# Rows owned by block and centred tile by tile, new phases for two tiles, and a new order of the last tile

## The chip, the cores and the metric

The kernel runs as one program on the 8 cores of one Trainium2 chip. Cores 2b and 2b+1 both compute batch element b up to the end of attention, and then each takes half of its 512 rows through the feed-forward part. Nothing passes between the cores. The metric is the time in microseconds (us) of the slowest core.

TensorE is PE in the profile (its weight loads PEld), VectorE is DVE, ScalarE is ACT, GpSimd is POOL and SyncE is SP.

## The reference

Four batch elements of 512 rows of width 512:

```
h[t]  = GRU(h[t-1], x[t])                      # h0 = cond, 512 steps one after another
a     = causal attention over h, 16 heads      # low-rank q and kv, rotary part
x1    = x + a
blk   = sums of x1 over 8 blocks of 64 rows    # then keys, score softmax, a mix of the 8 sums, Wo
x2    = layernorm(x1 + Wo(mix))                # the same 512-vector is added to every row
out   = x1 + down(silu(x2 up) * (x2 gate))     # ternary weights
```

## The kernel before, in words

**The loop.** The 512 steps of the recurrence run as a loop on PE, ACT and DVE. A step is a ring: PE multiplies the state by the recurrent weights (lines 428, 435, then 443 and 446), DVE transposes the r and z sums (L983, L984, L986) and reduces them (L977), ACT takes the tanh functions, DVE scans (L991, L997, L999) and writes the low part of the state (L1002), and PE starts the next step (L428).

**Work between the steps.** Each engine has a function `between(t)` that issues other work. PE issues it ahead of step t's matmuls, ACT and DVE behind their parts of step t. So a piece of work of step t stands on PE between the L446 of step t-1 and the L428 of step t, and on DVE between the L1002 and the next L983. For attention the rows are cut into tiles: tile 0 has 128 rows, tiles 1 to 6 have 64. A unit is one head in tile 0, and two heads in the others, so there are 16 + 6 x 8 = 64 units. `background()` (L85) gives each unit of tiles 0 to 5 its steps by hand: a first step, a `PACE` from unit to unit, and a phase for each part of its work. Its parts are `project_rope`, `project`, `copy_q`, `rotate` (L1067), `scores_latent` (L568), `scores_rope` (L576, L578), `row_max` (L1075), `exponent` (L843), `normalise` (L1081, L1083), `turn_probs` (L589), `copy_probs` (L865), `values` (L601), `copy_o` (with ACT's `output_high` L855, then DVE's L1088) and `output` (L616). After a tile's last unit come `add_attention` (L1095) and `sum_blocks` (L1129). Tile 0 has its units at steps 140, 143, ..., tile 5 at steps 460, 465, ..., 495, and both are done before step 512. `latent_at(t)` puts the next tile's low-rank projections into the 11 steps after a tile's end. DVE quantises the feed-forward weights in steps without other DVE work (`ternary`).

**The last tile.** Tile 6 needs the last state, so it follows the loop: latents (L466, L478), their root mean squares, and then eight units in a software pipeline. On PE, turn v does project_rope(v), project(v), turn_probs(v-2), output(v-3), scores(v), values(v-2). ACT does copy_q(v), copy_probs(v-2), exponent(v), output_high(v-2), and DVE rotate(v), row_max(v), copy_o(v-2), normalise(v). Where PE would wait, idle matmuls are issued for its clock (`warm`, L626).

**Mixing.** The keys and the projection of the eight block sums (L1352), sums over their width (L1368), softmax over 8, and the shift that all rows get. Beside it, DVE picks the core's 256 rows out of `x1_t` with a 0/1 factor (L1469, L1476). It takes the halves 0:256 and 256:512, since both cores of a pair run the same program. PE sums these rows over the width (L1375, 256 columns), DVE centres them (L1480) and adds the centred shift (L1507), and ACT squares (L1441). PE sums the squares (L1387), and the inverse root follows (L1510, L1544, L1513, L1393). `stay_warm` (L1360) issues idle matmuls at four places, `WARM_MIX`.

**Feed-forward.** 16 rounds of L1405 and L1413, back to back on PE, and four results out (L1536).

## Time and profile before

| what | value |
|---|---|
| time, median of 3 runs | 1579.9 us (1574.17 to 1587.63) |
| the profiled execution's own time | 1569.08 us |
| span of its slowest core (6) | 1567.5 us |
| spans of the 8 cores | 1559.8 to 1567.5 us |
| first and last step of the loop (L983), core 6 | 35.4 and 1443.7 us |
| first matmul of mixing (L1352) | 1499.55 us |
| first matmul of feed-forward (L1405) | 1518.10 us |

The loop takes 90% of the span, the last tile 3.6%, mixing 1.2% and feed-forward 3%. PE is called busy in 94% of the span, but within a step that is also time in which its matmuls end one behind another. All times of instructions below are those of core 6, in us from the start of its span.

### The profile page before, as it was taken

To read this page: it belongs to the slowest core of one execution; us is meant where nothing else is said; L and a number is where in the kernel's file an instruction comes from. 1 tells how busy PE (TensorE), PEld (TensorE's weight loads), DVE (VectorE), ACT (ScalarE), POOL (GpSimd) and SP (SyncE) were. 2 spreads that over 40 slices of the span, in tenths; PEclk is the share of its full clock that TensorE was granted. 3 is DMA by queue.
4 is the path that set the end of the run, shared out by engine and by line. 5 is a ranking of instruction groups with operands and counts; after the bars stand their busy time and mean duration, and the time that the engine had idled before them with its cause. 6 is when DMAs were issued, how large, how long until landed. Compare 5 with 4: busy or idle time off the path is not lost. (4 is left out here: it accounts for less than half of the span.)

```text
span 1567.5 us, 88973 instructions; the slowest of 8 cores (1559.8 to 1567.5 us)
## 1 busy us (share of the span) xinstructions
PE 1472.7 (94%) x38603; PEld 1146.9 (73%) x38603; DVE 1060.8 (68%) x5542; ACT 757.0 (48%) x4211; POOL 85.5 (5%) x159
## 2 busy tenths in 40 slices
PE   5999999999999999999999999999999999999998
PEld 4777776777777877777777776777777777777677
DVE  3566666777776777787777877766667666665443
ACT  4566655654444544444444444444445444444322
POOL 0000100001100000101110110000000000000000
PEclk9999998999999999999999999999999999999989
DMA  9212233421100000111111111000000000001300
GB/s 274 70 51 70 71 99 99 129 94 52 42 14 4 4 24 27 50 35 45 34 44 34 45 44 34 21 4 4 4 4 4 4 4 4 4 4 31 135 1 14
DMA packets 20935, 67.80 MB, mean 43 GB/s; under 512 B 4928, under 2 KB 7744, under 8 KB 20032
## 3 DMA queue, kind: packets, MB, share of 16 engines
q0 software_dynamic: 9984, 31.47, 6.9%
q1 hardware_dynamic: 10560, 30.65, 6.1%
q8 instruction: 302, 4.95, 1.3%
q14 instruction: 89, 0.73, 0.2%
HBM read 55.29 MB, written 6.82 MB: 40 GB/s over the span
## 5 line engine op out<-in xcount | busy, mean ns | idle before, releaser
L443 PEld LDWEIGHTS bank<-h_parts,late 128*128 128x128 f16 x8192 | 433.4, 96 | 117.6 <-issue 109.9
L443 PE MATMUL bank<-h_parts,late 128*128 128x2 f16 x8192 | 478.5, 165 | 1.3 <-issue 0.9
L446 PE MATMUL bank<-h_parts,late 128*128 128x4 f16 x8192 | 471.9, 165 | 0.0
L446 PEld LDWEIGHTS bank<-h_parts,late 128*128 128x128 f16 x8192 | 438.8, 96 | 0.0
L764 ACT ACTIVATE n_coef<-pre 128x4 f32<-128x4 f32 x512 | 106.9, 209 | 558.4 <-DVE pre L977 558.4
L428 PE MATMUL bank<-late,h_parts 128*2 128x256 f16 x8192 | 315.1, 272 | 63.1 <-DVE h_parts L997 57.1
L983 DVE STREAM_TRANSPOSE turn<-bank 128x128 f32<-128x128 f32 x512 | 162.0, 316 | 229.8 <-PE bank L435 225.3
L435 PE MATMUL bank<-late,h_parts 128*2 128x256 f16 x8192 | 316.8, 274 | 0.0
L428 PEld LDWEIGHTS bank<-late,h_parts 128*2 128x2 f16 x8192 | 150.4, 81 | 200.3 <-DVE h_parts L997 176.6
L435 PEld LDWEIGHTS bank<-late,h_parts 128*2 128x2 f16 x8192 | 195.1, 84 | 32.3 <-DVE h_parts L1002 1.0
L997 DVE TENSOR_TENSOR_SCAN h_parts<-h_coef,bank 128x32 f16<-128x32 f32 x512 | 112.8, 220 | 127.9 <-ACT bank L768 127.9
L977 DVE TENSOR_REDUCE pre<-turn 128x4 f32<-128x12 f32 x1024 | 160.5, 157 | 18.9
L766 ACT ACTIVATE h_coef<-pre 128x4 f32<-128x4 f32 x512 | 106.8, 209 | 75.7 <-DVE pre L977 1.2
L986 DVE STREAM_TRANSPOSE turn<-bank 128x64 f32<-128x64 f32 x512 | 122.9, 240 | 0.0
L777 ACT ACTIVATE bank<-h_full 128x8 f32<-128x8 f32 x511 | 90.1, 176 | 66.2 <-DVE h_full L999 60.8
L781 ACT ACTIVATE hist<-h_parts 128x8 f16<-128x8 f16 x512 | 120.1, 235 | 0.7 <-DVE h_parts L1002 0.7
L991 DVE TENSOR_TENSOR_SCAN n_sum<-n_coef,bank 128x24 f32<-128x24 f32 x512 | 104.2, 203 | 3.9 <-PE bank L446 1.7
L984 DVE STREAM_TRANSPOSE turn<-bank 128x64 f32<-128x64 f32 x512 | 106.1, 207 | 0.0
L1002 DVE TENSOR_TENSOR h_parts<-h_full,h_parts 128x4 f16<-128x4 f32 x512 | 91.1, 178 | 17.5
L790 ACT ACTIVATE turn<-late 128x8 f32<-128x8 f32 x512 | 102.7, 201 | 0.0
L999 DVE TENSOR_TENSOR_SCAN h_full<-h_coef,bank 128x32 f32<-128x32 f32 x512 | 99.7, 195 | 0.4
L768 ACT ACTIVATE bank<-n_sum 128x8 f32<-128x8 f32 x512 | 92.3, 180 | 2.3 <-DVE n_sum L991 1.7
(180 smaller groups left out, 1727.2 us busy)
## 6 DMA issues: line engine op xcount, KB each, us to landing
raw<-in_ffn POOLq DMA_DIRECT2D x96, 256.0 KB, 3.2
fold_in<-in_fold SPq DMA_DIRECT2D x16, 576.0 KB, 4.1
late<-tern_scratch SPq DMA_DIRECT2D x3, 2048.0 KB, 16.3
wqk_mem<-in_w_hh SPq DMA_DIRECT2D x4, 768.0 KB, 12.1
wvo_mem<-in_w_ih SPq DMA_DIRECT2D x4, 768.0 KB, 16.6
tern_scratch<-abs_out POOLq DMA_DIRECT2D x24, 128.0 KB, 2.4
tern_scratch<-tern_piece POOLq DMA_DIRECT2D x24, 128.0 KB, 2.3
w_rope_in<-in_w_rope SPq DMA_DIRECT2D x8, 192.0 KB, 4.4
```

The costliest lines, as they stand in the source:

```text
L428: pe.matmul(rz_bank[32 * j:32 * j + 2, 0:2 * P], h_parts[:, c, 6:8], w_low[:, c, j * 2 * P:j * 2 * P + 2 * P], start=(c == 0), stop=False, ...
L435: mm = pe.matmul(rz_bank[32 * j:32 * j + 2, 0:2 * P], h_parts[:, c, 4:6], w_high[:, c, j * 2 * P:j * 2 * P + 2 * P], start=False, stop=(c ...
L443: pe.matmul(n_terms[:, m, 1:5:2], w_low[:, c, RZ + m * P:RZ + m * P + P], h_parts[:, c, 6:7].to_broadcast([P, 2]), start=(m == 0 and c == ...
L446: mm = pe.matmul(n_terms[:, m, 1:5].rearrange("p (i s) -> p i s", i=2), w_high[:, c, RZ + m * P:RZ + m * P + P], h_parts[:, c, 4:6].unsque ...
L764: act.activation(n_coef[:, :, 3], pre[:, 0], ACT.Tanh, scale=0.5 / UP).then_inc(r_and_s, 1)
L766: act.activation(h_coef[:, :, 2], pre[:, 1], ACT.Tanh, scale=-0.5 / UP).then_inc(z_gate, 1)
L781: act.activation(hist[:, :, :, t].rearrange("p s c -> p c s"), h_parts[:, :, 4:6], ACT.Copy).then_inc(h_kept, 1)
L977: dve.tensor_reduce(pre[:, i], turn_sums[i], AX_X, ALU.add).then_inc(signal, 1)
L983: dve.transpose(turn[:, 0, :, 1:33], rz_bank[:, 0:P]).then_inc(turned, 1)
L984: dve.transpose(turn[:, 1, 0:C // 2, 1:33], rz_bank[:, P:P + HALF_P]).then_inc(turned, 1)
L986: dve.transpose(turn[:, 1, C // 2:, 1:33], rz_bank[:, P + HALF_P:2 * P]).then_inc(turned, 1)
L997: dve.tensor_tensor_scan(flat(h_parts[:]), flat(h_coef[:]), n_bank[:, 8 * C:16 * C], 0.0, ALU.mult, ALU.add).then_inc(h_done, 1)
```

## The change

A core now owns 32 rows of every block of 64, and no longer one half of the sequence. `x_own` and `x_mid` are the first and the second 32 rows of every block, as strided views of `x1_t` itself. `pick_rows` leaves the core's own rows in `x_own`. `row_means` lets PE sum them over the width, and `centre_rows` puts the centred rows over `x_mid`. For tiles 0 to 4 this stands in the loop, 2 and 4 steps after `sum_blocks` is due less one (output + 2 and output + 4). For tile 5 it is put among the units of the last tile, and for the last block of 64 it stays in mixing. In mixing, ACT squares straight from `x_mid` with the shift as its bias. Tile 0 has new phases and no special ones at its end. Tile 5 gets the pace and the phases of the other 64-row tiles, so that its last unit's `values` and `output` fall behind the loop. The last tile's units get a new order on three engines. The idle matmuls go from 8, 4, 14, 6 and 4, 8 and 4, 24, 8, 6 to 14, 6 and 8 and 20, 8, 6. The host puts the rows back in order.

```diff
-PHASES = {P: dict(project_rope=0, project=1, copy_q=1, rotate=1, scores_latent=3, scores_rope=3, row_max=3, exponent=4,
-                  normalise=4, turn_probs=6, copy_probs=6, values=8, copy_o=8, output=11),
+PACE = {P: 3, HALF_P: 6}
+PHASES = {P: dict(project_rope=1, project=1, copy_q=1, rotate=2, scores_latent=6, scores_rope=6, row_max=6, exponent=7,
+                  normalise=7, turn_probs=9, copy_probs=9, values=11, copy_o=11, output=14),
           HALF_P: dict(project_rope=1, project=2, copy_q=2, rotate=1, scores_latent=4, scores_rope=5, row_max=5,
-                       exponent=6, normalise=6, turn_probs=8, copy_probs=8, values=12, copy_o=12, output=15),
-          "last": dict(project_rope=2, project=2, copy_q=2, rotate=3, scores_latent=4, scores_rope=5, row_max=5,
-                       exponent=6, normalise=6, turn_probs=8, copy_probs=8, values=11, copy_o=11, output=13)}
-AT_END = {P: {2: dict(output=14), 1: dict(values=11, copy_o=11, output=14)},
-          HALF_P: {2: dict(output=14), 1: dict(values=14, copy_o=14, output=17)}, "last": {}}
+                       exponent=6, normalise=6, turn_probs=8, copy_probs=8, values=12, copy_o=12, output=15)}
+AT_END = {P: {}, HALF_P: {2: dict(output=14), 1: dict(values=14, copy_o=14, output=17)}}
 WARM = 4
-WARM_LATENTS = (8, 4, 14, 6)
-WARM_DRAIN = (4, 8)
-WARM_MIX = (4, 24, 8, 6)
+WARM_LATENTS = (14, 6)
...
     for g, (q, _) in enumerate(UNITS[:FIRST[-1]]):
-        pace = "last" if q == len(TILES) - 2 else TILES[q][1]
+        pace = TILES[q][1]
         if g == FIRST[q]:
             at = max(at, sum(TILES[q]) + FIRST_UNIT)
-        phases = {**PHASES[pace], **AT_END[pace].get(FIRST[q + 1] - g, {})}
+        before_last = q == len(TILES) - 2
+        phases = {**PHASES[pace], **({} if before_last else AT_END[pace].get(FIRST[q + 1] - g, {}))}
         for name, phase in phases.items():
             parts.setdefault(at + phase, []).append((name, g))
         if g + 1 in FIRST:
             parts.setdefault(at + phases["output"], []).append(("add_attention", g))
             parts.setdefault(at + phases["output"] + 1, []).append(("sum_blocks", g))
+            parts.setdefault(at + phases["output"] + 2, []).append(("pick_rows", g))
+            parts.setdefault(at + phases["output"] + 4, []).append(("centre_rows", g))
...
+                                                     "centre_rows")}
...
+        x_halves = x1_t[:].rearrange("p c (n h s) -> p c n h s", h=HALVES, s=OWN)
...
-                    pe.wait_ge(x1_done, q)
+                    pe.wait_ge(rows_centred, q)
...
+            def row_means(q):
+                blocks = slice(TILES[q][0] // BLK, sum(TILES[q]) // BLK)
+                pe.wait_ge(rows_picked, blocks.stop)
+                for c in range(C):
+                    mm = pe.matmul(y_bank[:, 0:TILES[q][1] // HALVES], ones[:], x_own[:, c, blocks], start=(c == 0),
+                                   stop=(c == C - 1))
+                mm.then_inc(row_mean_mm, 1)
...
+                    elif name == "centre_rows":
+                        row_means(UNITS[g][0])
...
             pe.wait_ge(turned, 3 * T)
-            warm(WARM_LATENTS[0])
+            values(FIRST[-1] - 1)
             for m in range(QC):
                 latent_q(last, m)
             for i in range(2):
                 latent_kv(last, i)
-            warm(WARM_LATENTS[1])
+            output(FIRST[-1] - 1)
             spread_keys(last)
             square_sums(last)
-            warm(WARM_LATENTS[2])
+            warm(WARM_LATENTS[0])
             spread_rms(last)
-            warm(WARM_LATENTS[3])
+            warm(WARM_LATENTS[1])
             value_rows(last)
-            for v in range(FIRST[-1], NU + 2):
-                if v < NU:
-                    if rope_leads(v):
-                        project_rope(v)
-                    project(v)
-                if FIRST[-1] <= v - 2:
-                    turn_probs(v - 2)
-                if FIRST[-1] <= v - 3:
-                    output(v - 3)
-                if v < NU:
-                    scores_latent(v)
-                    scores_rope(v)
-                if FIRST[-1] <= v - 2:
+            first = FIRST[-1]
+            def projections(g):
+                if rope_leads(g):
+                    project_rope(g)
+                project(g)
+            projections(first)
+            for v in range(first, NU):
+                scores_latent(v)
+                scores_rope(v)
+                if v >= first + 2:
                     values(v - 2)
-            warm(WARM_DRAIN[0])
+                if v + 1 < NU:
+                    projections(v + 1)
+                    if v >= first + 1:
+                        turn_probs(v - 1)
+                    if v == first + 1:
+                        row_means(last - 1)
+                    if v >= first + 2:
+                        output(v - 2)
+            turn_probs(NU - 2)
+            turn_probs(NU - 1)
+            values(NU - 2)
+            output(NU - 3)
+            values(NU - 1)
+            output(NU - 2)
             output(NU - 1)
-            warm(WARM_DRAIN[1])
+            warm(WARM_DRAIN)
...
+            output_high(FIRST[-1] - 1)
             for i in range(2):
...
-                if v < NU:
-                    copy_q(v)
-                if FIRST[-1] <= v - 2:
-                    copy_probs(v - 2)
-                if v < NU:
-                    exponent(v)
-                if FIRST[-1] <= v - 2:
-                    output_high(v - 2)
+            first = FIRST[-1]
+            copy_q(first)
+            for v in range(first, NU):
+                if v + 1 < NU:
+                    if v >= first + 2:
+                        output_high(v - 2)
+                    copy_q(v + 1)
+                exponent(v)
+                if v >= first + 1:
+                    copy_probs(v - 1)
+            output_high(NU - 3)
+            copy_probs(NU - 1)
+            output_high(NU - 2)
+            output_high(NU - 1)
...
                         dve.tensor_reduce(block_t[:, :, n:n + 1], x1_t[:, :, n * BLK:n * BLK + BLK], AX_X, ALU.add
                                           ).then_inc(blocks_summed, 1)
+            def pick_rows(q):
+                blocks = slice(TILES[q][0] // BLK, sum(TILES[q]) // BLK)
+                if q == 0:
+                    dve.wait_ge(ld_small, 16 * N_SMALL)
+                for n in range(blocks.start, blocks.stop):
+                    dve.wait_ge(blocks_summed, n + 1)
+                    dve.tensor_scalar(x_mid[:, :, n], x_mid[:, :, n], small["half_pick"][:, 1:2], None, ALU.mult
+                                      ).then_inc(half_picked, 1)
+                    dve.wait_ge(half_picked, n + 1)
+                    dve.scalar_tensor_tensor(x_own[:, :, n], x_own[:, :, n], small["half_pick"][:, 0:1], x_mid[:, :, n],
+                                             ALU.mult, ALU.add).then_inc(rows_picked, 1)
+            def centre_rows(q):
+                blocks = slice(TILES[q][0] // BLK, sum(TILES[q]) // BLK)
+                means = y_bank[:, 0:TILES[q][1] // HALVES].rearrange("p (n s) -> p n s", s=OWN)
+                dve.wait_ge(row_mean_mm, q + 1)
+                for c in range(C):
+                    centred = dve.scalar_tensor_tensor(x_mid[:, c, blocks], means, -1.0 / D, x_own[:, c, blocks], ALU.mult,
+                                                       ALU.add)
...
+            copy_o(FIRST[-1] - 1)
             for i in range(3):
...
             rms_on_diagonal(last)
             scale_latents(last)
...
-                    rotate(v)
-                    row_max(v)
-                if FIRST[-1] <= v - 2:
-                    copy_o(v - 2)
-                if v < NU:
-                    normalise(v)
+            first = FIRST[-1]
+            rotate(first)
+            for v in range(first, NU):
+                row_max(v)
+                if v + 1 < NU:
+                    if v >= first + 2:
+                        copy_o(v - 2)
+                    rotate(v + 1)
+                normalise(v)
+                if v == first:
+                    sum_blocks(last - 1)
+                    pick_rows(last - 1)
+                elif v == first + 1:
+                    centre_rows(last - 1)
+            copy_o(NU - 3)
+            copy_o(NU - 2)
+            copy_o(NU - 1)
...
             mm.then_inc(sums_mm, 1)
...
             pe.wait_ge(own_done, 2)
             for c in range(C):
-                mm = pe.matmul(mean_bank[:, 0:TO], ones[:], x_own[:, c, :], start=(c == 0), stop=(c == C - 1))
...
             for c in range(C):
-                act.wait_ge(xc_done, C + c + 1)
-                act.activation(xc_sq[:, c, :], xc[:, c, :], ACT.Square).then_inc(sq_done, 1)
+                if c == 0:
+                    act.wait_ge(shift_done, 1)
+                    act.wait_ge(last_centred, 1)
+                act.activation(by_block(xc_sq[:, c]), x_mid[:, c], ACT.Square, bias=centred_shift[:, c:c + 1]
+                               ).then_inc(sq_done, 1)
...
-            dve.tensor_scalar(x_own[:], x1_t[:, :, 0:TO], half_pick[:, 0:1], None, ALU.mult).then_inc(own_done, 1)
+            dve.tensor_scalar(x_mid[:, :, NBLK - 1], x_mid[:, :, NBLK - 1], half_pick[:, 1:2], None, ALU.mult
+                              ).then_inc(own_done, 1)
+            dve.wait_ge(own_done, 1)
...
             dve.wait_ge(mean_mm, 1)
             dve.wait_ge(own_done, 2)
             for c in range(C):
...
-            step(dve.tensor_scalar(centred_shift[:], shift_t[:], stat[:, 2:3], None, ALU.mult))
-            dve.wait_ge(xc_done, C)
+            dve.tensor_scalar(centred_shift[:], shift_t[:], stat[:, 2:3], None, ALU.mult).then_inc(shift_done, 1)
+            dve.wait_ge(shift_done, 1)
+            dve.wait_ge(last_centred, 1)
             for c in range(C):
-                dve.tensor_scalar(xc[:, c, :], xc[:, c, :], centred_shift[:, c:c + 1], None, ALU.add
+                dve.tensor_scalar(by_block(xc[:, c]), x_mid[:, c], centred_shift[:, c:c + 1], None, ALU.add
```

Not shown: the semaphores, PE's call of `row_means` where `centre_rows` is due, the first `output` of a tile now waiting for `rows_centred` in place of `x1_done`, the last block's pick and centring in mixing (the same instructions on 32 rows), and the result lines, which read `x_own` block by block.

## Rows read from the trace of the kernel before

**Rows 1.** One line's instructions: L983, in tile 0's and in tile 5's steps.
```profile
L983 DVE STREAM_TRANSPOSE turn<-bank x54: 316/317/318, 419.4 to 568.0; 128x128 f32<-128x128 f32 x54
L983 DVE STREAM_TRANSPOSE turn<-bank x53: 307/317/318, 1297.2 to 1443.7; 128x128 f32<-128x128 f32 x53
```

**Rows 2.** Timeline, a quiet step. Start, duration, engine, line, operation, [idle before].
```profile
1300.62 0.17 PE L446 MATMUL bank<-h_parts,late 128*128 128x4 f16 x1
...
1301.55 0.28 PE L428 MATMUL bank<-late,h_parts 128*2 128x256 f16 x4 [0.24 <-DVE h_parts L997]
...
1299.95 0.32 DVE L983 STREAM_TRANSPOSE turn<-bank 128x128 f32<-128x128 f32 x1 [0.83 <-PE bank L435]
...
1301.64 0.18 DVE L1002 TENSOR_TENSOR h_parts<-h_full,h_parts 128x4 f16<-128x4 f32 x1
1302.65 0.32 DVE L983 STREAM_TRANSPOSE turn<-bank 128x128 f32<-128x128 f32 x1 [0.83 <-PE bank L435]
```

**Rows 3.** Timeline of PE and DVE, a full step of tile 0.
```profile
450.59 0.83 PE L616 MATMUL bank<-parts_mem,wvo_mem 128*128 128x128 f16 x12
451.26 0.44 PE L601 MATMUL bank<-fold_in,x_t 128*128 128x128 f32 x2
451.63 0.39 PE L428 MATMUL bank<-late,h_parts 128*2 128x256 f16 x8
...
452.21 0.60 DVE L1067 TENSOR_TENSOR q_rot<-bank,rope_q 64x128 f32<-64x128 f32 x2
452.85 0.32 DVE L983 STREAM_TRANSPOSE turn<-bank 128x128 f32<-128x128 f32 x1
```

**Rows 4.** Timeline of PE and DVE, tile 5: `values` and what DVE does after it.
```profile
1327.90 1.33 PE L601 MATMUL bank<-fold_in,x_t 128*128 128x128 f32 x8
1329.16 0.28 PE L428 MATMUL bank<-late,h_parts 128*2 128x256 f16 x4
...
1332.03 0.28 DVE L1088 TENSOR_TENSOR parts_mem<-bank,parts_mem 128x128 f16<-128x128 f32 x1
```

**Rows 5.** Timeline of DVE: the step in which `pick_rows` of tile 0 is put.
```profile
594.72 0.66 DVE L1049 SCALAR_TENSOR_TENSOR q_lat<-x_t,ln_q,bank 128x64 f32<-128x64 f32 x3
595.46 0.32 DVE L983 STREAM_TRANSPOSE turn<-bank 128x128 f32<-128x128 f32 x1
```

**Rows 6.** Timeline of PE: the last tile, its front, middle and drain.
```profile
1458.57 1.12 PE L568 MATMUL bank<-x_t,q_t 128*128 128x512 f32 x2 [0.98 <-ACT q_t L835]
...
1468.21 1.10 PE L568 MATMUL bank<-x_t,q_t 128*128 128x512 f32 x2
...
1473.08 0.68 PE L568 MATMUL bank<-x_t,q_t 128*128 128x512 f32 x1
...
1491.87 0.87 PE L616 MATMUL bank<-parts_mem,wvo_mem 128*128 128x64 f16 x24 [0.76 <-DVE parts_mem L1088]
```

**Rows 7.** Timeline of PE, DVE and ACT: mixing.
```profile
1502.01 1.87 PE L1368 MATMUL bank<-key_terms,ones 128*128 128x16 f32 x8
...
1504.52 3.61 PE L1375 MATMUL bank<-x_own,ones 128*128 128x256 f32 x8
1507.94 0.99 PE L1380 MATMUL bank<-proj_t,ones 128*128 128x8 f32 x8
1508.78 2.78 PE L1360 MATMUL bank<-mix_key 128*128 128x256 f16 x24
1512.18 1.95 PE L1387 MATMUL bank<-ones,xc_sq 128*128 128x1 f32 x16 [0.62 <-ACT xc_sq L1441]
...
1511.06 0.23 DVE L1504 TENSOR_SCALAR centred_shift<-shift_t,stat 128x4 f32<-128x4 f32 x1
...
1501.34 1.27 DVE L1476 SCALAR_TENSOR_TENSOR x_own<-x_t,half_pick,x_own 128x1024 f32<-128x1024 f32 x1
```

**Rows 8.** Stretches of core 6: length, busy PE PEld DVE ACT POOL, PEclk, DMA.
```profile
1504.50:1508.00 3.50, 3.50 (x11) 2.78 (x10) 0.00 (x0) 0.00 (x0) 1.30 (x1) 0.50 0.00 0
...
1518.50:1522.00 3.50, 3.49 (x16) 1.81 (x17) 1.67 (x5) 1.94 (x3) 0.00 (x0) 0.55 0.02 5
```

More of the change, by code:

```diff
@@ L28 @@
 NBLK, BLK = 8, T // 8
+OWN = BLK // HALVES
 QSCALE = float(1.0 / np.sqrt(DN + DR))
@@ L677, in _ @@
             for at, parts in parts_at.items():
-                if any(name in ("project", "scores_latent", "scores_rope", "values", "output") for name, _ in parts):
+                if any(name in ("project", "scores_latent", "scores_rope", "values", "output", "centre_rows") for name, _ in parts):
                     busy.add(at)
@@ L1233, in _ @@
             mean_squares(last)
+            add_attention(last - 1)
             rms_on_diagonal(last)
@@ L1647 @@
                                   core_ids=list(range(NCORES)))
-    return np.stack([r["out_0"].transpose(2, 1, 0) for r in result.results]).reshape(B, T, D)
+    rows = np.stack([r["out_0"].transpose(2, 1, 0) for r in result.results]).reshape(B, HALVES, NBLK, OWN, D)
+    return rows.transpose(0, 2, 1, 3, 4).reshape(B, T, D)
```

60 lines of the change are left out of this document (35 added, 25 removed).

## The prediction

> **What bounds the kernel now.** I took the two frames from the table above. The profiled execution took 1569.1 us for a span of 1567.5. The median of the runs shown, 1579.9, lies 0.7% above it. My sum is made against the profiled execution and carried over by the ratio.
>
> Next I took the starts of L983, one per step, since their distances are the lengths of the steps. A quiet step is 2.70 us [rows 2]. A ring with no background in its way can't be made shorter by this change, so the loop can gain only what its steps lose above 2.70. In tile 0's stretch 53 steps take 148.6 us, which is 5.5 more than 53 x 2.70. In tile 5's stretch 52 steps take 146.5, 6.1 more than 52 x 2.70 [rows 1].
>
> The timeline of one step shows what there is to spare. PE is free from the last L446 (1300.62, with its issue until 1300.65) to L428 at 1301.55, so 0.90 us. DVE is free from L1002 (1301.64, with 0.10 to the next issue) to L983 at 1302.65, so 0.9 us. Background that is longer pushes the ring back by its excess [rows 2]. The two excesses don't add up: PE's lies ahead of DVE's in the same interval, and the longer one counts. A step that DVE has made long also gives PE that much more room in the next one.
>
> Then the last tile. In the middle PE has no idle time, and 4.87 us a unit (1468.21 to 1473.08) is its own work. Idle time stands only at the front (0.98 and others) and in the drain (0.76 the longest) [rows 6]. In mixing the timeline shows a chain, with PE at 1.2 GHz, a granted clock of 0.50, from 1504.5 to 1508 [rows 7, 8].
>
> **Tile 0.** Old phases put project_rope (every second unit) behind turn and scores, and rotate beside normalise. rotate of an odd head then ends at 452.81, so that L983 comes at 452.85 and the step is 2.96 long. In the same step PE's output and values (0.67 + 0.37 from 450.59) set L428 0.13 late [rows 3]. New phases put rotate beside copy_o: 0.28 [rows 4] + 0.60 = 0.88 against 0.9, so about nothing. project_rope goes beside project: 18 matmuls of 128 columns at (451.26 - 450.59)/12 = 0.056 are 1.0 us against 0.90, so 0.1, or 0.17 if they take 0.06. Per six steps: twice 0.13, one 0.13, and nothing else, so 0.4 against the old 0.13 + 0.13 + 0.13 + 0.27 = 0.66. Over eight pairs and the start, with two stray losses of 0.24 left in, the stretch has some 3.2 in place of 5.5: a gain of **2.3**. At its end, step 193 now holds output and values beside 24 latent matmuls of 64 columns (about 0.029 each, half of 0.056): 0.67 + 0.37 + 0.69 = 1.73 against 0.90, a loss of **0.85**.
>
> **Tile 5.** values of 8 pieces takes 1.26 from 1327.90 and costs 0.36 [rows 4]. It stays in the loop for seven units of eight: 2.5 against 2.9. The old rest of 6.1, some 3.2, is DVE's copy_o and normalise behind it (0.11, seven times) and output beside turn_probs (0.25, seven times) with small change. At pace 6 output has a step of its own. turn_probs stands beside project, about 0.12 eight times. That makes 5.0 in all, a gain of **1.1**.
>
> **The picks in the loop.** Two DVE instructions on 4 x 32 elements for each block of 64, six blocks in tiles 0 to 4. They stand behind L1049, which ends at 595.38 with L983 at 595.46: 0.08 to spare at most [rows 5]. By the nearest size, 128 elements, one is 0.28 [rows 4]. The first has one tensor operand less, I take 0.2, and 0.04 for the wait. A block costs 0.42, less the overlap with L1049: 0.35 for tiles 1 to 4, 0.75 for tile 0 with two blocks, so a loss of **2.1**. From below I bound a block at 0.15, from above at 2.0, the two whole passes over 1024 elements of the old kernel, of which L1476 was 1.27 [rows 7]. 128 elements are far nearer the former.
>
> **Row sums and centring in the loop.** Eight passes of PE per tile (4 products in fp32). L1380 has passes of 0.12 with few columns [rows 7], so 0.95, behind a transpose of 0.2. That is 0.25 over PE's room. But DVE's 0.35 of the pick comes one interval earlier and gives PE that much. I take **0.2** in all five tiles, 0 to 1.3 as bounds. The four centring instructions end within DVE's 0.9, at 0.17 each.
>
> **The last tile.** values and output of unit 55 replace idle matmuls. They wait for nothing late, but output's 24 matmuls take 0.71 where the 4 idle ones had 0.52: **+0.2**. At the front, copy_q(1) waited behind exponent(0) and rotate(1) behind normalise(0). The new order puts them ahead. copy_q can start at 1457.6, so scores(1) go from 1458.57 to 1457.95, and their rotary part no longer waits. Followed through with the durations of the rows, the fourth unit's scores start at 1466.6 in place of 1468.21, the 0.45 for the row means of tile 5 included. From there 4.87 a unit stays. In the drain PE does turn(6), turn(7), values(6), output(5), values(7), output(6), output(7). It waits 0.95 for normalise(7) and hardly elsewhere, and ends 1.0 earlier against its start than before. Sum **-2.6**. If the old idle time came back at another place, it would be -1.0. If nothing waited, -3.5.
>
> **Mixing.** The two large picks vanish, but were hidden. L1375 with 256 columns, 3.6 us, becomes eight passes like L1368's, 1.75 at 1.2 GHz [rows 7]. The idle block of 4 goes too. So the projection's sums end about 1507.7 (old places, 1508.9 before), but DVE no longer centres 256 columns, and score and exp are done by then. From the sums to the shift there are 1.1 left, so the shift is there 2.7 earlier than 1511.29. ACT squares at once, without the first xc piece (0.4). But the 20 idle matmuls stand ahead of L1387: at 0.116 each, partly at the low clock, they end at 1510.0 (old places), and L1387 starts there instead of 1512.18. A gain of 2.2 to 3.1, depending on which ends last: I take **-2.5**. The squares of strided rows cost the same by assumption. The rest of mixing is unchanged.
>
> **Sum.** -2.3 + 0.85 - 1.1 + 2.1 + 0.2 (loop, about -0.2) + 0.2 - 2.6 - 2.5 = -5.1. 1569.1 becomes 1564.0, and 1579.9 x 1564.0/1569.1 = **1574.8**.
>
> **Rivals.**
> First, the clock takes mixing's gain back. L1375's 3.6 us were the heavy work of the low stretch, and the idle matmuls behind it ran at 2.4 GHz, 0.116 each. With less of it, PE could stay at 1.2 GHz. The 20 idle matmuls then take 0.213 each, 4.3 us, and stand ahead of L1387, and its 16 passes take 3.3: mixing is 0.5 longer instead of 2.5 shorter. The total is -2, 1578. Against it: 20 idle matmuls of 256 columns follow at once. Chance 0.17. The Trainium skill (TensorE: Matmul & The Clock Gate, HAM oscillation) says that idle gaps throw PE back to the low clock. The trace agrees as far as it goes: it has 0.50 in this stage, which has such gaps, and full clock in the gapless middle of the last tile.
>
> Second, the clock favours the kernel. On core 6 the first 3.5 us of feed-forward ran at a granted 0.50 to 0.55 [rows 8], 1.75 us lost, and other cores lost none there. With that gone and mixing at its best, -9: 1571. Chance 0.15.
>
> Third, slower: DVE's picks. It decides above 0.42 + 5.1/6 = 1.3 us a block: then six blocks eat the whole gain. At 2.0 a block the loop is 9.5 longer, total +4.4: 1584. It would also hold the ring if picks of 32-element runs were slow. Against it: 128 elements in 0.28. Chance 0.08.
>
> Fourth, the change does nothing on the whole, since the new waits in the last tile come to as much as the old: -2.5, 1577. Chance 0.12.
>
> **How the numbers follow.** The forecast itself, 1574.8 within 1571.5 and 1578, has 0.48. The rivals' times lie between 1571 and 1584. The bounds of the unknown costs (picks, row sums, drain, clock) add up to 4 to 6 either way, and a median of few runs that spread from 1574 to 1588 moves by some us. So the range is 1566 to 1583. One per cent is 16 us, about what a measurement of this kernel can tell from no change. No case reaches 16 us by its own terms. Faster by more than 1% has 0.07, slower 0.04, within 1% 0.89.
>
> **What would show it.** Right: quiet steps still 2.70; tile 0's stretch near 146.5; one step of about 3.5 near step 193; steps with picks near 3.0; L568 to L568 still 4.87 in the last tile, the first gap of 0.98 gone; L1387 some 5 us earlier against the loop's end. Wrong: a loop longer or shorter by over 2 us, units of the last tile above 4.9, or idle matmuls at a granted 0.50 right ahead of L1387.

## The result and the profile after

| | before | after |
|---|---|---|
| time, median of 11 runs each, beside each other | 1571.6 us | 1567.1 us |
| ratio of times, 95% interval | | 0.9956 (0.9935 to 0.9977) |
| the same on another chip, 23 and 12 runs | 1569.9 us | 1566.8 us |
| ratio there | | 0.9964 (0.9948 to 0.9980) |
| the profiled execution's own time | 1569.1 us | 1567.3 us |
| spans of the 8 cores in it | 1559.8 to 1567.5 us | 1555.1 to 1565.7 us |
| median span of a core, second chip | 1562.6 us (168 spans) | 1557.1 us (80 spans) |

The change makes the kernel about 0.4% faster, which is within one per cent. The ratios leave out executions in which a whole die ran at a lower clock, and the row of best4 further down is read from cores 0 to 3 for the same reason. The metric is the slowest of eight cores, so two readings are kept apart here: what a core gains, and which core ends last.

The page of the slowest core, 4, and the spans and mean clocks of some cores:

```profile
span 1565.7 us, 89045 instructions; the slowest of 8 cores (1555.1 to 1565.7 us)
...
PEclk9699999999999999999999999999999999999979
```

```profile
core 0: 1558.6 us, clock 0.994
...
core 4: 1565.7 us, clock 0.986
...
core 6: 1555.1 us, clock 0.994
```

Core 4 is 10.6 us longer than core 6 with the same program. The second digit of PEclk is a 6 and the last but one a 7: it lost time in two places, near the start of the loop and in mixing. Both are read below.

**The loop.** The starts of the ring's transpose (now L1023, L983 before), core 4:

```profile
L1023 DVE STREAM_TRANSPOSE turn<-bank x54: 316/317/318, 421.5 to 568.0; 128x128 f32<-128x128 f32 x54
L1023 DVE STREAM_TRANSPOSE turn<-bank x53: 306/317/318, 1299.5 to 1444.8; 128x128 f32<-128x128 f32 x53
```

Against [rows 1], tile 0's 53 steps take 146.5 us instead of 148.6, and tile 5's 52 steps 145.3 instead of 146.5. A quiet step is still 2.70. The rest of this text gives a stretch of the loop by its excess over 2.70 us a step, with the median core taken for each step, and other stages by their length on the median core. The first step is that between the first two transposes.

| stretch | before | after |
|---|---|---|
| steps 140 to 192, tile 0 | 5.47 | 3.40 |
| steps 193 to 203, its end | 0.46 | 2.24 |
| steps 204 to 459, tiles 1 to 4 | 7.83 | 8.31 |
| steps 460 to 511, tile 5 | 6.06 | 4.94 |
| loop's end to mixing | 55.81 | 53.22 |
| mixing | 18.5 | 16.2 |
| feed-forward | 48.7 | 48.7 |

Most cores agree within 0.1 on these. Mixing spreads (17.1 to 18.6 us before, 15.8 to 18.9 after), feed-forward took 49.4 to 49.6 on three cores before, and a core that meets a lower clock in the loop stands out. The table is of one execution of each kernel. In a second trace of the changed kernel (after_same, below) the loop's rows are the same within 0.05, but mixing takes 17.4. The timeline of DVE, core 4, shows the picks (L1179, L1182): first the step with two blocks of tile 0, which answers to [rows 5], then one of tile 1.

```profile
595.58 0.66 DVE L1089 SCALAR_TENSOR_TENSOR q_lat<-x_t,ln_q,bank 128x64 f32<-128x64 f32 x3
596.15 0.28 DVE L1179 TENSOR_SCALAR x_t<-x_t,half_pick 128x128 f32<-128x128 f32 x1
596.47 0.35 DVE L1182 SCALAR_TENSOR_TENSOR x_t<-x_t,half_pick 128x128 f32<-128x128 f32 x1
596.74 0.28 DVE L1179 TENSOR_SCALAR x_t<-x_t,half_pick 128x128 f32<-128x128 f32 x1
597.06 0.35 DVE L1182 SCALAR_TENSOR_TENSOR x_t<-x_t,half_pick 128x128 f32<-128x128 f32 x1
597.33 0.31 DVE L1023 STREAM_TRANSPOSE turn<-bank 128x128 f32<-128x128 f32 x1
...
768.57 0.32 DVE L1023 STREAM_TRANSPOSE turn<-bank 128x128 f32<-128x128 f32 x1 [0.70 <-PE bank L445]
...
771.10 0.28 DVE L1179 TENSOR_SCALAR x_t<-x_t,half_pick 128x128 f32<-128x128 f32 x1
771.42 0.35 DVE L1182 SCALAR_TENSOR_TENSOR x_t<-x_t,half_pick 128x128 f32<-128x128 f32 x1
771.69 0.31 DVE L1023 STREAM_TRANSPOSE turn<-bank 128x128 f32<-128x128 f32 x1
774.29 0.32 DVE L1023 STREAM_TRANSPOSE turn<-bank 128x128 f32<-128x128 f32 x1 [0.57 <-PE bank L445]
```

A block takes 0.59 us (596.15 to 596.74, 771.10 to 771.69), and the ring's transpose starts the moment the last pick lets it: no idle time stands before L1023. That step is 3.12 long, the next one 2.60. Three of the four tiles have this; the step of tile 2 (330) is 3.37.

**A wait that went away.** Before, step 291 took 3.7 to 3.9 us on every core. DVE, core 0 of the kernel before:

```profile
833.26 0.48 DVE L1108 SCALAR_TENSOR_TENSOR abs_out<-raw,limits,abs_out 128x256 f16<-128x256 f32 x1
835.10 0.35 DVE L1120 TENSOR_SCALAR abs_out<-raw,limits 128x256 f16<-128x256 f32 x1 [1.36 <-DMA raw<-in_ffn]
```

A piece of the quantising had a step in which its input had not landed, and it held the ring for 1.36 us. The transfer itself took no longer than others (3.25 us from issue to landing), but POOL issued it late. POOL, core 0 before, and the same transfer on core 0 after:

```profile
828.64 0.54 POOL L1262 DMA_DIRECT2D tern_scratch<-tern_piece  x1 [12.50 <-DVE tern_piece L1108]
831.76 0.55 POOL L1256 DMA_DIRECT2D raw<-in_ffn  x1 [2.58 <-issue]
...
851.74 0.55 POOL L1334 DMA_DIRECT2D raw<-in_ffn  x1 [2.58 <-issue]
```

The gap of 2.58 us, in which POOL waits for nothing that the profile shows, stands ahead of the same transfer in both kernels. What it is was not tried. Before, DVE needed this piece two steps after the step that let POOL issue it (290 after 288). The pieces stand in steps without other work for DVE, and new phases and picks changed which steps these are: now it is five steps (300 after 295), and step 291 takes 2.70. This is worth 0.88 with the short step behind it, it is an effect of the change, and it was no term of the forecast.

**The last tile.** Timeline of PE, core 4, to be laid beside [rows 6] (L578 was L568, L599 was L589, L637 are the row sums):

```profile
1459.12 1.13 PE L578 MATMUL bank<-x_t,q_t 128*128 128x512 f32 x2 [0.37 <-ACT q_t L869]
...
1462.32 0.98 PE L637 MATMUL bank<-x_t,ones 128*128 128x32 f32 x8
1463.13 1.10 PE L578 MATMUL bank<-x_t,q_t 128*128 128x512 f32 x2
...
1467.89 1.10 PE L578 MATMUL bank<-x_t,q_t 128*128 128x512 f32 x2
...
1472.65 1.10 PE L578 MATMUL bank<-x_t,q_t 128*128 128x512 f32 x2
...
1491.32 0.66 PE L599 MATMUL bank<-ident,fold_in 128*128 128x128 f32 x4 [0.99 <-DVE fold_in L1123]
```

The loop ends at 1444.84 here and at 1443.73 before. So the second unit's scores start 14.28 behind it instead of 14.84, the fourth unit's 23.05 instead of 24.48, and from there a unit takes 4.76 instead of 4.87. The gap of 0.98 has become 0.37, and the one of 0.99 in the drain is new. The row sums of tile 5 delay the next scores by 0.81 (1462.32 to 1463.13).

**Mixing.** PE and ACT, core 4, and the same on core 0. L1455 are the row sums of the last block (L1375 with 256 columns before), L1460 was L1380, L1441 are the idle matmuls, L1467 was L1387, and L1485 is feed-forward:

```profile
1501.98 1.89 PE L1455 MATMUL bank<-x_t,ones 128*128 128x32 f32 x8
...
1503.68 1.85 PE L1460 MATMUL bank<-proj_t,ones 128*128 128x8 f32 x8
...
1505.39 4.43 PE L1441 MATMUL bank<-mix_key 128*128 128x256 f16 x20
...
1506.83 1.71 ACT L1523 ACTIVATE xc_sq<-x_t,centred_shift 128x256 f32<-128x256 f32 x4 [1.67 <-DVE centred_shift L1585]
...
1509.61 3.41 PE L1467 MATMUL bank<-ones,xc_sq 128*128 128x1 f32 x16
...
1516.99 1.02 PE L1485 MATMUL bank<-x_hi,late 128*128 128x256 f16 x3
```

```profile
1497.06 1.25 PE L1455 MATMUL bank<-x_t,ones 128*128 128x32 f32 x8
...
1499.83 4.43 PE L1441 MATMUL bank<-mix_key 128*128 128x256 f16 x20
...
1501.27 1.71 ACT L1523 ACTIVATE xc_sq<-x_t,centred_shift 128x256 f32<-128x256 f32 x4 [1.31 <-DVE centred_shift L1585]
...
1504.05 2.11 PE L1467 MATMUL bank<-ones,xc_sq 128*128 128x1 f32 x16
...
1509.86 0.70 PE L1485 MATMUL bank<-x_hi,late 128*128 128x256 f16 x2
```

On both cores the 20 idle matmuls take 4.43, 0.22 each, and so they do on six of the eight. They stand ahead of L1467, though ACT begins its squares 1.4 us after their start. On core 0 the clock is back soon after L1467 has begun (2.11 long, and 5.81 from its start to that of L1485), on core 4 it is not (3.41 and 7.38). The stretches of core 4 (length, busy time of PE, PEld, DVE, ACT and POOL, PEclk, DMA):

```profile
47.00:70.00 23.00, 23.00 (x414) 16.31 (x411) 9.31 (x54) 9.31 (x51) 1.61 (x3) 0.50 0.12 36
1501.00:1517.00 16.00, 16.00 (x75) 13.15 (x74) 4.87 (x23) 2.76 (x8) 2.33 (x2) 0.50 0.00 1
```

In the first of them the ring itself runs at 1.2 GHz. Its steps, core 4:

```profile
54.80 0.32 DVE L1023 STREAM_TRANSPOSE turn<-bank 128x128 f32<-128x128 f32 x1 [1.89 <-PE bank L445]
58.61 0.32 DVE L1023 STREAM_TRANSPOSE turn<-bank 128x128 f32<-128x128 f32 x1 [1.89 <-PE bank L445]
```

A step takes 3.81 us, 1.11 more than at full clock, and there are seven or so in a row: 8 us. Core 2 loses 6 us in the same way, the others at most a step. The kernel before has such stretches too, on cores 2 and 3 near the loop's start and on core 6 from step 81.

### The profile page after: what moved, and what is told of

It is laid out like the page before. It is cut to its first block and busy times, and to the rows that moved or that the text cites. A ratio compares the mean times of both kernels' runs of the same rounds, so it can differ in the third digit from the quotient of the medians.

```text
span 1565.7 us, 89045 instructions; the slowest of 8 cores (1555.1 to 1565.7 us)
## 1 busy us (share of the span) xinstructions
PE 1478.0 (94%) x38619; PEld 1155.2 (74%) x38619; DVE 1065.8 (68%) x5580; ACT 756.7 (48%) x4211; POOL 85.4 (5%) x159
## 3 DMA queue, kind: packets, MB, share of 16 engines
q8 instruction: 302, 4.95, 1.3%
## 5 line engine op out<-in xcount | busy, mean ns | idle before, releaser
L1023 DVE STREAM_TRANSPOSE turn<-bank 128x128 f32<-128x128 f32 x512 | 162.1, 317 | 228.7 <-PE bank L445 224.9
L1017 DVE TENSOR_REDUCE pre<-turn 128x4 f32<-128x12 f32 x1024 | 160.7, 157 | 18.9
## 6 DMA issues: line engine op xcount, KB each, us to landing
wvo_mem<-in_w_ih SPq DMA_DIRECT2D x4, 768.0 KB, 16.2
```

The source lines that it names most:

```text
L1017: dve.tensor_reduce(pre[:, i], turn_sums[i], AX_X, ALU.add).then_inc(signal, 1)
L1023: dve.transpose(turn[:, 0, :, 1:33], rz_bank[:, 0:P]).then_inc(turned, 1)
```

## The experiments

The theory is that the forecast's terms are right one by one, and that a core's gain of 5 to 6 us reaches the slowest core less what the clock takes. Its rivals were that the new order of the last tile or the picks do something else than they were costed at, and that the idle matmuls decide mixing. The stages are those of the median core of each kernel, as above, in one execution. The changed kernel has 3.40, 2.24, 8.31, 4.94, 53.22 and 16.2 in these columns. The last columns are the median span of a core over all executions and, where the kernel was timed in rounds, the ratio to the kernel before.

| kernel | tile 0 | its end | tiles 1-4 | tile 5 | to mixing | mixing | core | ratio |
|---|---|---|---|---|---|---|---|---|
| t0_old | 5.47 | 1.38 | 7.70 | 4.95 | 53.22 | 17.6 | 1556.7 | |
| last_old | 3.40 | 2.25 | 8.3 | 4.95 | 57.97 | 17.6 | 1562.6 | |
| mix_all | 3.40 | 1.33 | 6.79 | 5.25 | 52.49 | 17.4 | 1555.6 | 0.9978 (0.9955 to 1.0001) |
| warm0 | 3.40 | 2.25 | 8.3 | 4.95 | 53.22 | 16.0 | 1556.6 | |
| warm40 | 3.40 | 2.25 | 8.3 | 4.95 | 53.22 | 18.1 | 1558.3 | |
| pick_later | 3.40 | 1.84 | 7.2 | 5.05 | 53.22 | 16.6 | 1555.9 | |
| best1 | 3.4 | 2.7 to 8.4 | | | 53.2 | | 1560.4 | 0.9994 (0.9978 to 1.0010) |
| best2 | 3.4 | 3.3 to 7.9 | | | 52.5 | | 1558.4 | 0.9973 (0.9955 to 0.9991) |
| best3 | 3.40 | 0.75 or 2.1 | 6.8 | 5.23 | 52.49 | 18.3 | 1555.6 | 0.9937 (0.9917 to 0.9957) |
| best4 | 3.4 | 1.27 | 7.1 | 5.0 | 53.22 | 17.4 | 1556.1 | 0.9963 (0.9936 to 0.9991) |

**t0_old**: the old phases of tile 0, with its special ones at the end, in the changed kernel.

```diff
-PHASES = {P: dict(project_rope=1, project=1, copy_q=1, rotate=2, scores_latent=6, ..., values=11, copy_o=11, output=14),
+PHASES = {P: dict(project_rope=0, project=1, copy_q=1, rotate=1, scores_latent=3, ..., values=8, copy_o=8, output=11),
-AT_END = {P: {}, HALF_P: ...
+AT_END = {P: {2: dict(output=14), 1: dict(values=11, copy_o=11, output=14)}, HALF_P: ...
```

> The changed kernel with the old phases of tile 0 and their special end; all else stays. Theory A (steps lose what PE or DVE exceeds its room of 0.90 us by): the 53 steps of tile 0's stretch take 2.1 us more than in the changed kernel (5.5 in place of 3.4 above 2.70 each), and the step 193 of 3.53 us goes back to 2.70, so the loop is 1.2 us longer; last tile (53.2 us from the last step to mixing) and mixing are unchanged. Rival: the time came from elsewhere in the loop (code or DMA placement), then the stretch stays near 3.4.

Measured: tile 0 takes 5.47 as before the change, its end 1.38 instead of 2.24. The phases are worth 2.07 in their own stretch, and they cost 0.86 at its end. The expectation left out a third effect: tiles 1 to 4 take 7.70 instead of 8.31. Step 330 goes from 3.37 to 3.12, step 339 from 2.94 to 2.70 and step 219 from 2.88 to 2.75, on the median core. The phases of tile 0 move the pieces of the quantising there too, but why these steps grow was not tried. Over the whole stretch from step 140 on, the new phases are thus worth 0.6 and not 1.2. Mixing takes 17.6 with the same instructions, which is a matter of the clock (see warm0).

**last_old**: the old order of the last tile's units on PE, ACT and DVE. Row sums, picks and centring of tile 5 stay in the last tile.

```diff
-            projections(first)
-            for v in range(first, NU):
-                scores_latent(v)
...
+            for v in range(FIRST[-1], NU + 2):
+                if v < NU:
+                    if rope_leads(v):
+                        project_rope(v)
+                    project(v)
+                if FIRST[-1] <= v - 2:
+                    turn_probs(v - 2)
+                if v == FIRST[-1] + 2:
+                    row_means(last - 1)
...
```

> The changed kernel with the old order of the last tile's units on all three engines, with 4 idle matmuls ahead of the last output as before; the values and output of the unit before it stay behind the loop, and tile 5's row sums and centring stay in the pipeline. Theory A (the reorder removes waits at both ends): from the last step to mixing 55.8 to 56.5 us in place of 53.2, 2.6 or more longer, with PE idle some 1.0, 0.5 and 0.3 us ahead of the second and third units' scores again. Rival (the gain is that of the idle matmuls taken out): 53.2 to 54.

Measured: 57.97 us from the loop's end to mixing, 4.75 more than after the change and 2.2 more than in the kernel before. PE's waits on core 2 (line waited for, us, times, longest):

```profile
PE bank L578 <- ACT q_t L858: 1.3, 2, 1.0
PE bank L586 <- DVE q_rot L1091: 1.3, 1, 1.3
PE bank L626 <- DVE parts_mem L1112: 1.2, 3, 0.8
PE bank L626 <- DVE x_t L1175: 1.0, 1, 1.0
```

The expectation was 1.5 to 2.2 us too low. The row sums take 0.8 of PE (as above), `output` waits 1.0 for DVE's centring (L1175), and the rotary scores wait 1.3 for the rotation (L1091), 0.5 in the kernel before. So the old order was not only slower by what it idled. It had no room for the new work, which the new order takes in without such a wait.

**mix_all**: all picks, row sums and centring stand in mixing, over 1024 elements and 256 columns, as strided views. Nothing of them is in the loop.

```diff
-            parts.setdefault(at + phases["output"] + 2, []).append(("pick_rows", g))
-            parts.setdefault(at + phases["output"] + 4, []).append(("centre_rows", g))
...
-                    if v == first + 1:
-                        row_means(last - 1)
...
-            dve.tensor_scalar(x_mid[:, :, NBLK - 1], x_mid[:, :, NBLK - 1], half_pick[:, 1:2], None, ALU.mult
+            dve.tensor_scalar(x_mid, x_mid, half_pick[:, 1:2], None, ALU.mult
```

> The changed kernel with all picking, row sums and centring back in mixing, on the same strided rows (one instruction pair over 1024 elements, sums over 256 columns), nothing of it in the loop. Theory A: the loop gains what the picks cost there, 1.0 us in tile 0 and 0.42 in each of tiles 1 to 4, less 0.1 given back in the next step, 2.2 in all, and the last tile gains 0.45 of row sums; mixing loses 1.5 to 2.2 us, since the 256-column sums take 3.6 us at 1.2 GHz again. Net against the changed kernel -1 to 0 us: owning rows by block pays for nothing. Rival (owning rows by block carries the gain): mixing 4 us longer and the time 2 or more us above the changed kernel.

Measured: the loop gives back 0.91 at tile 0's end and 1.52 in tiles 1 to 4, the last tile 0.73, and tile 5 takes 0.3 more. Mixing takes 17.4, 1.2 more than in the first trace of the changed kernel and as much as in the second. A core ends about 1.5 us earlier than in the changed kernel, on another chip. So moving the ownership into the loop doesn't pay: it costs 2.4 there (0.3 less with tile 5) and 0.7 in the last tile, for at most 1.2 in mixing. The ratio as such can't tell the two kernels apart.

**warm0** and **warm40**: `WARM_MIX[0]` is 0 or 40 instead of 20.

```diff
-WARM_MIX = (20, 8, 6)
+WARM_MIX = (0, 8, 6)
```

> The changed kernel without the 20 idle matmuls ahead of the sums of squares. Theory A (they stand in the way): PE starts the sums of squares when the first square is there, about 2 us (at 1.2 GHz up to 3 us) earlier after the projection's sums, but the clock stays at 0.50 for longer, so that the sums of squares take 3.4 us in place of 1.9; from mixing to feed-forward 15.5 to 17 us on most cores, about what it is. Rival (they are what brings the clock back in time for feed-forward): feed-forward starts earlier but runs its first 3 to 7 us at 0.50, and takes 50 to 52 us in place of 48.7.

> The changed kernel with 40 idle matmuls ahead of the sums of squares in place of 20. Theory A (they stand in the way, in program order): 20 more passes take 2.1 us at full clock and up to 4.2 at 1.2 GHz, so from mixing to feed-forward 18.5 to 20.5 us in place of 15.8 to 18.9. Rival (the engine reaches full clock sooner and gains it back): 16 to 17.5.

Measured: mixing takes 16.0 (15.6 to 17.1) with none and 18.0 or 19.3 with forty, against 16.2 with twenty in the first trace. With none, L1467 waits for the squares, not for idle matmuls, but its 16 passes then run at 1.2 GHz. PE on core 3 of warm0:

```profile
1499.75 3.57 PE L1467 MATMUL bank<-ones,xc_sq 128*128 128x1 f32 x16 [1.84 <-ACT xc_sq L1523]
```

But the 16.2 is not what twenty take as a rule. Seven kernels here have the same mixing as the changed one (it itself twice, t0_old, last_old, pick_later, best1, best4). Of their 52 cores 20 take up to 16.4 us, 27 take 17.2 to 17.6, and 5 over 18.8: the median is 17.4. None of the eight cores of warm0 is above 17.1. So the twenty seem to cost about a microsecond and bring nothing that shows, though warm0 is a single execution, and forty stand in the way.

**pick_later**: picks three, and centring five steps after `output`.

```diff
-            parts.setdefault(at + phases["output"] + 2, []).append(("pick_rows", g))
-            parts.setdefault(at + phases["output"] + 4, []).append(("centre_rows", g))
+            parts.setdefault(at + phases["output"] + 3, []).append(("pick_rows", g))
+            parts.setdefault(at + phases["output"] + 5, []).append(("centre_rows", g))
```

> The changed kernel with pick_rows one step later (behind query_low, 0.35 us of DVE, in place of scale_latents, 0.85) and row sums and centring one step later too, so that the row sums have a step without the transpose. Theory A: in tiles 1 to 4 picks fit into DVE's room, and the steps of 3.12 us go back to 2.70 (-0.42 each, +0.1 each for the room that they had given); tile 0's step of 3.70 becomes 3.3. The 256 steps from 204 to 460 lose 7.0 us above 2.70 each in place of 8.3, the 11 steps before them 1.9 in place of 2.24. Rival (the two instructions per block cost the ring something wherever they stand): both stay within 0.2 of what they were.

Measured: 1.4 us less in the loop, 0.4 at tile 0's end and 1.1 in tiles 1 to 4, less 0.1 in tile 5. At tile 0 the picks now stand behind an instruction that holds DVE for 0.27 (L1095) instead of a group that holds it for 0.76 (L1086 and three of L1089), and the same holds in the other tiles. The price of a pick is set by what it is put behind.

**best1** and **best2**: pick_later and mix_all, each with three changes at tile 0's end, meant to take the 0.83 of step 193 away.

```diff
-AT_END = {P: {}, HALF_P: ...
+AT_END = {P: {3: dict(output=13), 2: dict(output=13), 1: dict(values=12, copy_o=12, output=14)}, HALF_P: ...
```

> Picks and row sums one step later as in the run pick_later, and tile 0's last three units with phases of their own (output of the third and second last a step earlier, values of the last a step later), so that no step holds output, values and latents. Theory A: step 193 falls from 3.53 to 2.9, the 11 steps from 193 lose 1.2 above 2.70 each in place of 2.24, loop 2.0 us shorter than in the changed kernel on every core. The ratio to the kernel before 0.994 to 0.996.

> All picking, row sums and centring in mixing as in the run mix_all, and the same phases at tile 0's end. Theory A: the 11 steps from 193 lose 0.6 in place of 1.32 above 2.70 each, all else as in mix_all, so 0.7 us below mix_all and 2.5 us below the changed kernel on a core in the same state of the clock. The ratio to the kernel before 0.993 to 0.997. Rival: the 256-column row sums at 1.2 GHz in mixing cost more than the loop gains, and it is not faster than the changed kernel.

Measured: a miss. Step 193 shrinks to 2.89, but step 198 grows to 4.3 to 5.9. Timeline, core 5 of best2, and the stretch behind it:

```profile
576.01 0.28 DVE L1123 TENSOR_TENSOR parts_mem<-bank,parts_mem 128x128 f16<-128x128 f32 x1
...
576.44 0.77 PE L501 MATMUL bank<-ones,lat_sq 128*64 128x1 f32 x6 [1.36 <-DVE parts_mem L1123]
...
580.13 0.32 DVE L1018 STREAM_TRANSPOSE turn<-bank 128x128 f32<-128x128 f32 x1 [3.84 <-PE bank L442]
```

```profile
584.17:592.42 8.25, 8.25 (x145) 5.48 (x145) 4.66 (x24) 2.37 (x14) 0.00 (x0) 0.50 0.01 3
```

PE's next sums of squares (L501) wait for the bank that DVE's `copy_o` (L1123) reads. Given to the step before, `copy_o` comes behind the ring's last scan, PE idles 1.36 us with the ring's matmuls queued behind. The granted clock is 0.50 from 576.1, before that gap has ended, until 593.2. The two together cost up to 7 us. The Trainium skill (TensorE: Matmul & The Clock Gate, HAM oscillation) says that idle gaps throw PE back to the low clock; here the fall stands at the end of the gap.

**best3** and **best4**: the same without the part for the last unit.

```diff
-AT_END = {P: {}, HALF_P: ...
+AT_END = {P: {3: dict(output=13), 2: dict(output=13)}, HALF_P: ...
```

> The kernel with all owning of rows in the mixing, and the outputs of units 13 and 14 of tile 0 given 13 steps after their projections in place of 14; unit 15's values and copy_o stay where they are. The theory that the stall near step 198 (4.3 to 5.9 us) came from copy_o(15), moved ahead of the sum of squares of unit 16, expects no such stall: step 198 near 2.8, steps 193 to 204 together 0.6 to 1.4 us above 2.70 each (1.3 with all owning in the mixing and nothing else changed, 3.3 to 7.9 with copy_o moved too). The rival, that any earlier output there makes the stall, expects 3 us or more in those steps. Against the kernel before: ratio 0.994 to 0.998.

> The changed kernel with the picks three and the centring five steps after the output, and the same two outputs at 13. The theory expects steps 193 to 204 at 1.2 to 1.9 us above 2.70 each (1.84 without the earlier outputs), no step 198 above 3.0, mixing as in the changed kernel (near 16.2 us), and a ratio of 0.993 to 0.997 against the kernel before; the rival expects 3 us or more in those steps.

Measured: step 198 is 2.86, steps 193 to 203 have 0.75 (best3) and 1.27 (best4) over 2.70 each. So the moved `copy_o` is shown to be the cause of the stall. On four cores of best3 step 197 took 4.0 to 4.1, 1.3 more, with the clock at 0.50, and it fell there with no gap of PE over 0.5 us ahead of it on the two of these cores where this was read. So the clock can fall at that place without the stall. Why it does on some cores only is open.

**The changed kernel and best3 once more**, on one chip.

> The changed kernel as it is, beside the next one on one chip. The sum of the per-core terms (about -5.9 us of 1569) expects a ratio of 0.9955 to 0.9970 against the kernel before. The rival, that the carrying over to the median of three runs was right and the kernels differ by less, expects 0.998 or more. The clock near the start of the loop should again be at 0.50 on one or two of eight cores, and mixing should last 15.8 to 16.4 us on most cores and over 17.3 on some.

> All owning of rows in the mixing, and the outputs of units 13 and 14 of tile 0 a step earlier, once more, beside the changed kernel on one chip. By the spans per core it stands about 2.1 to 3.4 us below the changed kernel in the loop and the last tile and 1.5 to 2 above it in the mixing, so 0.5 to 2 us faster: ratio 0.9940 to 0.9965 against the kernel before, and within 0.001 to 0.002 of the changed kernel's. The rival, that its 0.9937 was its true size and it beats the changed kernel by more than can be put down to chance, expects a ratio at least 0.0025 below the changed kernel's.

Measured: ratios of 0.9964 (0.9948 to 0.9980) and 0.9964 (0.9935 to 0.9993), medians of 1566.8 and 1562.2. The median span of a core is 1557.1 and 1554.1, against 1562.6 before. The two readings of best3 differ, since one of its executions at 1581.8 weighs on the ratio. Its cores are 3 us shorter and its median is 4.7 us lower, but that it beats the changed kernel is not shown by the intervals. For the changed kernel the expectation of mixing missed: only three of its cores take 16.2 to 16.4 us, four 17.2 to 17.6, and one 18.9.

## Why the prediction was right or wrong

| term | forecast | measured |
|---|---|---|
| tile 0 | -2.3 | -2.07 |
| `output` and `values` beside the latents, step 193 | +0.85 | +0.83 |
| picks and row sums in the loop | +2.3 | +2.4 |
| tile 5 | -1.1 | -1.12 |
| the DMA wait of step 291 | none | -0.88 |
| last tile, front and drain | -2.4 | -2.59 |
| mixing, the median core | -2.5 | -2.2, in the second trace -1.1 |
| sum | -5.1 | -5.6, or -4.5 |
| median span of a core | | -5.5 |

The size of the change was forecast well: -5.1, with -4.5 to -5.6 by its terms and -5.5 by the spans. Part of that is luck. The forecast gave 2.5 for mixing, where 1.1 is nearer to what most executions show, and it had nothing for the wait of step 291. The terms of the loop aren't independent either: t0_old shows that of the 2.07 of tile 0 and the 2.4 of the picks 0.6 in tiles 1 to 4 goes away with the old phases.

The time was missed: 1574.8 against 1567.1. That is inside the range of 1566 to 1583, but below the 1571.5 to 1578 of the forecast itself. **The step that failed is the carrying over**: "The median of the runs shown, 1579.9, lies 0.7% above it. My sum is made against the profiled execution and carried over by the ratio." Those three runs were no fair sample. Of 75 other executions of the kernel before, the median is 1569.1, the profiled execution's own time, and only ten reach 1579.9. Made against 1569.1 the sum gives 1564.0, and against the 1571.6 of the runs beside the changed kernel 1566.5. As recorded, the forecast lies above what the kernel before takes.

Point by point:

**Picks.** A block was put at 0.42 and takes 0.59, the two instructions 0.28 and 0.35. That step missed by 0.17. It stayed small since more of it than I thought lies in time that DVE had free: 0.33 net in three of tiles 1 to 4 (3.12 and 2.60 for two steps of 2.70), 0.58 in tile 2, 0.91 at tile 0.
**The last tile.** The front came nearly as followed through: the fourth unit's scores 1.43 earlier against the loop's end, forecast 1.6. The row means of tile 5 in it were put at 0.45 and take 0.81. "From there 4.87 a unit stays" was wrong: it is 4.76, 0.4 over the units that follow. The drain was 0.7 shorter, not 1.0.

**Mixing.** L1467 starts 10.3 us into mixing on core 0, forecast 10.45, before 12.6. The price of 0.116 for an idle matmul was wrong: twenty took 4.43 on six cores, and 3.58 and 3.99 on the two others. On core 0 L1467 came in time all the same, since L1449 ran at 2.4 GHz there (1.04, against 1.87 in [rows 7]) and PE reached the idle ones sooner. On core 7 L1449 takes 1.87, L1467 starts 11.8 into mixing, and mixing lasts 17.6. The forecast itself had named idle matmuls at a granted 0.50 right ahead of L1387 as a sign of being wrong, and they came: 0.22 each is 1.2 GHz. So the mechanism of this term failed in part, and its size hung on the clock of the sums ahead.

**The first rival happened on one core.** It said 4.3 us for the 20 idle matmuls, 3.3 for L1387's passes, and mixing 0.5 longer. Core 4 has 4.43, 3.41 and 18.93 in all, 0.4 more than before. Core 4 is the slowest core, so it is this core that the profiled time shows. That is why the profiled executions differ by 1.8 us while the median core gains 5.5. As a case for all cores it fell: in this execution five of eight have 15.8 to 16.4, two 17.3 and 17.6. But it was not far off: in half of the 52 cores above mixing gains 0.9 to 1.3, and in 5 it is longer than before.

**The third rival** asked for 1.3 us a block, and it takes 0.59. **The second** (a clock that favours) and **the fourth** (nothing in the last tile) fell too: the median core gains 5.5 and not 9, and last_old shows what the new order holds. The second had also misread its row. Feed-forward lasts 49.4 on core 6 before, so the low clock lost 0.7 there and not 1.75, and cores 3 and 4 lost as much; after it is 48.7 to 48.8 on all eight.

## What to carry to other kernels

A sum of local terms can come out about right and the forecast still miss by its base: make it against the execution whose trace was read, and ask of a median of three how far it is from it. Small work put into a ring costs what it exceeds the free time of its engine in that step, so look for the step with the most room, and first for a step that other work has already made short. A stage whose length hangs on the clock takes more than one trace to read: one execution said 16.2 us for mixing, and the next 17.4. Where an edit moves the producer of a shared bank, list who waits for it on the in-order queue before giving it a new place.

## What the runs showed that I had not expected

A core's clock can halve in the ring itself. Stretches of steps of 3.81 us, at a granted 0.50 and with PE busy throughout (23.00 of 23 us on core 4), come on some cores of most kernels here, often near the loop's start, and cost 8 us where there are seven in a row. With the clock in mixing they decide which core is last.

Near the loop's start something stands ahead of them. PE, core 4 after:

```profile
44.46 0.18 PE L456 MATMUL bank<-h_parts,late 128*128 128x4 f16 x1 [1.05 <-issue]
```

On 27 of the 112 cores in the 14 traces here PE stops once for 0.7 to 1.9 us at this place, some 10 us after the first step, and the profile shows nothing that it waits for. On 16 of the 27 the granted clock then falls to 0.50 within the next few steps, and on none of the other 85 does it fall there. So the gap goes before the fall, but does not always bring it. What stops PE is open, and so is the stretch of core 6 of the kernel before, which began at step 81.

Mixing with the same program takes from 15.0 to 19.0 us, and the cores differ in the granted clock. On core 4 of best3's second run (best3_same) it stayed at 2.4 GHz through all sums, and fell only later:

```profile
1488.87 1.97 PE L1447 MATMUL bank<-x_t,ones 128*128 128x256 f32 x8
...
1491.49 2.35 PE L1433 MATMUL bank<-mix_key 128*128 128x256 f16 x20
1494.60 1.95 PE L1459 MATMUL bank<-ones,xc_sq 128*128 128x1 f32 x16 [0.76 <-ACT xc_sq L1515]
...
1500.52 1.39 PE L1477 MATMUL bank<-x_hi,late 128*128 128x256 f16 x4
```

There the 20 idle matmuls end before the squares are ready, as the forecast had it. On twelve of the 16 cores of best3 and best3_same the same L1447 takes 3.76. What makes the clock stay on one core and fall on its neighbour was not found.

The strided views (32 of every 64 elements) cost DVE nothing: L1589's four passes over them take 1.14, as L1507's over contiguous rows did. ACT's four squares went from 1.34 (L1441 before) to 1.71. "The squares of strided rows cost the same by assumption" was thus wrong by 0.37, hidden under the idle matmuls. Whether the stride or the added bias costs it was not tried apart.
